# Row statistics of the attention inputs moved from VectorE to GpSimd, as pairwise sums

### What is the reference?

```python
def _layernorm(x, axis=-1, eps=1e-05):
    m = jnp.mean(x, axis=axis, keepdims=True)
    v = jnp.var(x, axis=axis, keepdims=True)
    return (x - m) / jnp.sqrt(v + eps)
...
x = x + jnp.tanh(g_xattn[0]) * _L0_xattn_ref(_layernorm(x, axis=-1), ctx_2048, ctx_2048)   # 8 heads
x = x + jnp.tanh(g_ffn[0]) * _L0_ffn_ref(_layernorm(x, axis=-1), w_router, w_gate, ...)    # 16 experts, 4 a token, and a shared one
return x
```

### What does the change do?

VectorE takes the statistics of batches 0 to 2 only. For batches 3 to 15 GpSimd squares the rows, adds halves of rows and of squares until two columns are left, and works out the negated mean, the variance and its power -1/2; it does this at the end of odd steps. The load of rows and context moves to the front of SyncE's odd step.

```diff
@@ block.sync, slot @@
             def slot(s):
+                if s.q % 2 == 1 and s.before(NG - 5):
+                    load_rows(2 * s.r + 3 + s.q // 2, (s.q // 2 + 1) % 2, True)
                 if s.before(NG - 2):
                     sp.wait_ge(vm_done, s.g + 1)
                     load_values(s.q % 2, 2 * s.r + s.q // 2 + 1, s.q % 2)
...
-                if s.q % 2 == 1 and s.before(NG - 5):
-                    load_rows(2 * s.r + 3 + s.q // 2, (s.q // 2 + 1) % 2, True)
@@ block.gpsimd @@
+            def statistics_by_halves(b, j, n):
+                pool.wait_ge(x_loaded[j], 16 * n + 16)
+                pool.sem_inc(pool_waited, 1)
+                pool.wait_ge(q_lo_done, b - 1)
+                at = 10 * (b - 3)
+                half = D // 2
+                pool.tensor_tensor(xn[j][:, :], x_in[j], x_in[j], ALU.mult).then_inc(summed, 1)
+                pool.tensor_tensor(halves[:, 0, :], x_in[j][:, 0:half], x_in[j][:, half:D], ALU.add).then_inc(summed, 1)
+                pool.wait_ge(summed, at + 2)
+                pool.tensor_tensor(halves[:, 1, :], xn[j][:, 0:half], xn[j][:, half:D], ALU.add).then_inc(summed, 1)
+                for i in range(7):
+                    half //= 2
+                    pool.wait_ge(summed, at + 3 + i)
+                    pool.tensor_tensor(halves[:, :, 0:half], halves[:, :, 0:half], halves[:, :, half:2 * half],
+                                       ALU.add).then_inc(summed, 1)
+                pool.wait_ge(summed, at + 10)
+                both = halves[:, :, 0:2]
+                pool.tensor_tensor(sums[:, :], both[:, :, 0], both[:, :, 1], ALU.add).then_inc(sum_done, 1)
+                pool.wait_ge(sum_done, b - 2)
+                pool.sem_inc(pool_waited, 1)
+                pool.tensor_scalar(neg_mean[j][:, :], sums[:, 0:1], -1.0 / D, 1.0, ALU.mult, ALU.mult).then_inc(nm_done, 1)
+                pool.tensor_scalar(var_eps[:, :], sums[:, 1:2], 1.0 / D, EPS, ALU.mult, ALU.add).then_inc(ve_done, 1)
+                pool.wait_ge(nm_done, b - 1)
+                pool.tensor_tensor(mean_square[:, :], neg_mean[j][:, :], neg_mean[j][:, :], ALU.mult).then_inc(ms_done, 1)
+                pool.wait_ge(ms_done, b - 2)
+                pool.wait_ge(ve_done, b + 1)
+                pool.tensor_tensor(var_x[:, :], var_eps[:, :], mean_square[:, :], ALU.subtract).then_inc(vx_done, 1)
+                pool.wait_ge(vx_done, b - 2)
+                pool.tensor_tensor(rstd[j][:, :], var_x[:, :], expo[:, :], ALU.pow).then_inc(rstd_done, 1)
@@ block.gpsimd, prepare @@
-                deviation(b, j)
-                negative_mean(b, j)
+                if s.known() and s.g == 0:
+                    deviation(b, j)
+                    negative_mean(b, j)
@@ block.gpsimd, slot @@
                     normed(batch_late(s), 1 if s.q == 1 else 0)
+                if s.q % 2 == 1 and s.before(NG - 5):
+                    statistics_by_halves(2 * s.r + 3 + s.q // 2, (s.q // 2 + 1) % 2, s.r + 1 + s.q // 2)
@@ block.vector, slot @@
-                if prepared(s) and not first:
-                    statistics(q // 2, s.r + 1)
...
-                if prepared(s) and not first:
-                    dve.wait_ge(bn_done, 2 * s.r + q // 2 + 3)
-                    dve.sem_inc(dve_waited, 1)
-                    first_variance(2 * s.r + q // 2 + 2, q // 2)
```

More of the change, by code:

```diff
@@ L227, in gated_block @@
         neg_mean2 = sb("neg_mean2", [P, 1])
+        halves = sb("halves", [P, 2, D // 2])
+        mean_square = sb("mean_square", [P, 1])
+        sums = sb("sums", [P, 2])
+        var_x = sb("var_x", [P, 1])
         x_in, k_in = ([y_all[:, b * D:(b + 1) * D] for b in (B - n, B - n + 1)] for n in (2, 4))
@@ L271, in gated_block @@
         bn2_done, mv2_done, ve2_done, rstd2_done, yn_done = (sem(n) for n in ("bn2_done", "mv2_done", "ve2_done", "rstd2_done", "yn_done"))
+        summed, sum_done, ms_done, vx_done = (sem(n) for n in ("summed", "sum_done", "ms_done", "vx_done"))
         nm_done, nm2_done = sem("nm_done"), sem("nm2_done")
```

### What did one profiled run look like?

How to read it: one execution, slowest core, us unless ns; L and a number is a source line. 1 busy time by engine, 2 the same in 40 slices (tenths; PEclk the granted TensorE clock), 3 DMA queues, 4 the chain that set the end, 5 groups by cost and what they waited for, 6 DMA issues and landing times.

```text
span 1123.4 us, 21490 instructions
## 1 busy us (share of the span) xinstructions
PE 1094.6 (97%) x5718; PEld 738.5 (66%) x5719; DVE 811.1 (72%) x1164; ACT 529.0 (47%) x1055; POOL 569.3 (51%) x624
## 2 busy tenths in 40 slices
PE   2999999999999999999999999999999999999998
PEld 1344444444444448887888878888888888878887
DVE  5799999999999329753443566666666666649887
ACT  1588888888888731111111144444444444421110
POOL 3235544554453313057668257665845756148762
PEclk9999999999999999999999999999999999999999
DMA  8667777777776029934564166667675676433665
GB/s 225 170 182 211 219 222 207 202 236 202 212 202 187 30 77 405 375 139 165 200 222 169 66 197 216 195 182 228 183 223 180 188 222 180 139 105 104 181 195 185
DMA packets 138864, 214.34 MB, mean 191 GB/s; under 512 B 16192, under 2 KB 61760, under 8 KB 138816
## 3 DMA queue, kind: packets, MB, share of 16 engines
q1 hardware_dynamic: 108062, 131.11, 39.5%
q0 software_dynamic: 18016, 61.88, 17.6%
q10 hardware_dynamic: 12738, 20.76, 5.5%
HBM read 117.48 MB, written 91.75 MB: 186 GB/s over the span
## 4 chain that ended last, share of the span: by engine, by line
PE 63%; DVE 0%; ACT 0%; issue 0%
PE score_ps L144 21%; PE score_ps L1763 19%; PE d_ps L1789 10%; PE d_ps L1720 8%; PE o_ps L1720 3%; PE d_ps L1777 1%; PE o_ps L1777 1%; PE o_ps L1672 0%; PE o_ps L1675 0%; DVE y_all L1526 0%; PE score_ps L1684 0%; DVE th L1618 0%; PE o_ps L1692 0%; DVE hid L1623 0%; PE o_ps L1691 0%; ACT th L1379 0%
## 5 line engine op out<-in xcount | busy, mean ns | idle before, releaser
L742 DVE TENSOR_REDUCE maxima<-score_ps 128x2 f32<-128x1024 f32 x256 | 302.4, 1216 | 25.9 <-PE score_ps L856 25.7
L689 ACT ACTIVATE probs<-sb_ps 128x512 f32<-128x512 f32 x512 | 270.3, 595 | 54.8 <-PE sb_ps L883 54.5
L144 PE MATMUL score_ps<-yn_t,w_split 128*128 128x512 f32 x1056 | 254.7, 398 | 0.0
L1763 PE MATMUL score_ps<-w_split,x_split 128*128 x948 | 246.9, 398 | 0.0
L144 PEld LDWEIGHTS score_ps<-yn_t,w_split 128*128 128x128 f32 x1056 | 197.1, 188 | 51.8 <-issue 5.6
L1763 PEld LDWEIGHTS score_ps<-w_split,x_split 128*128 128x128 f32 x948 | 172.2, 188 | 32.5
L856 PE MATMUL score_ps<-places,q_stack 48*128 48x512 f32 x512 | 167.4, 482 | 22.4 <-DMA q_stack<-q_dram 17.3
L883 PE MATMUL sb_ps<-q_stack,places 50*128 50x512 f32 x512 | 172.8, 444 | 0.8 <-ACT probs L689 0.7
L1221 POOL CAST w_split<-w_raw 128x1024 fp32r<-128x1024 f32 x63 | 66.9, 1062 | 180.5 <-POOLq L1321 107.3
L1226 POOL TENSOR_TENSOR w_split<-w_raw,w_split 128x1024 fp32r<-128x1024 f32 x63 | 153.3, 2433 | 4.1
L894 PE MATMUL o_ps<-probs,v_t 128*17 128x512 f32 x1024 | 137.4, 609 | 0.0
(11 more groups left out here) (158 smaller groups left out, 1181.8 us busy)
## 6 DMA issues: line engine op xcount, KB each, us to landing
xs_dram<-zero SPq DMA_DIRECT2D x1, 20224.0 KB, 58.7
res_dram<-stage ACTq DMA_DIRECT2D x79, 256.0 KB, 2.5
places<-k_dram SPq DMA_DIRECT2D x64, 192.0 KB, 3.5
q_stack<-q_dram SPq DMA_DIRECT2D x64, 192.0 KB, 4.0
stage<-xs_dram SPq DMA_DIRECT2D x160, 64.0 KB, 2.3
h_split<-xs_dram SPq DMA_DIRECT2D x156, 64.0 KB, 2.3
w_raw<-in_L_ffn_w_gate_dram POOLq DMA_DIRECT2D x16, 512.0 KB, 4.4
w_raw<-in_L_ffn_w_up_dram POOLq DMA_DIRECT2D x16, 512.0 KB, 6.8
```

Of the source, the lines that this page charges most:

```text
L144: mm = pe.matmul(dst[i], w[:, k, f * P:(f + 1) * P], self.yn_t[:, b, k, t * self.SPAN:(t + 1) * self.SPAN], start=(k == 0 and n == 0), sto ...
L689: act.activation(probs_of(s.q, c)[:, head(j)[2], :], sb_ps[:, bank_of_score(s, e), :], ACT.Exp, scale=SCALE).then_inc(exp_done, 1)
L742: dve.tensor_reduce(maxima[q % 2][:, :].rearrange("p (h u) -> p u h", u=8)[:, u, :], sa_ps[:, pair_of_unit(q, g, u), :, :], AX_X, ALU.max) ...
L1763: mm = pe.matmul(gu_ps[j], x_split[j][:, b, k, :], w_split[:, bass.ds(at + (a * 3 * ex.PIECE + k * 2 * FE), 2 * FE)], start=(n == 0), stop ...
```

### What were the times without the change?

| | before |
|---|---|
| median time | 1124.58 us |
| profiled execution: time, span | 1125.15 us, 1123.4 us |
| granted TensorE clock | 1.00 |
| busy PE, VectorE, ScalarE, GpSimd, whole span | 1094.6, 811.1, 529.0, 569.3 us |
| in 196 to 302 us (attention, 106 us): PE, VectorE, ScalarE, GpSimd | 106.0, 100.4, 93.8, 53.0 us |

### Faster or slower?

Change in run time: +3.7%.

| | before | after |
|---|---|---|
| median time | 1124.46 us | 1166.01 us (1162.93 to 1169.94, 4 runs) |
| ratio | 1 | 1.0369, 95% interval 1.0354 to 1.0384 |
| profiled execution: time, span | 1125.15, 1123.4 us | 1164.98, 1163.2 us |
| granted TensorE clock, mean | 1.00 | 0.975 |
| TensorE's transposes of maxima, 3rd to 29th | 54.90 to 343.58 us | 54.27 to 383.67 us |

What follows compares the result with a forecast made beforehand. The prediction took VectorE to set the attention part's pace, with GpSimd's late split stalling TensorE 2.0 us in 13 double steps, +26 us. Less some regained stall it took +1.7 each, +22 us: 1146 us, range 1126 to 1160.

Steps and rivals of the forecast that it cites:

- VectorE sets the pace, its relief is worth 11 us if nothing else ends last: Attention part: VectorE's maxima fill 92.3 of 106 us; dropping its statistics for 13 batches frees 13 x 0.855 = 11 us.
- some of the stall is regained, as VectorE has less to do: Double steps: VectorE's lighter load wins back part of TensorE's stall; with earlier rows considered too, +26 us became +22.
- the chance that the rows come earlier: Input rows there at 211.2 us would leave an excess of only 0.2 to 0.4 us a double step, +5 us.
- The chain on GpSimd takes 7.8 us: GpSimd's added squares, shrinking sums and last small operations, with handovers, take 7.8 us in all, ahead of the splits.
- The rows land at about 213: Input rows, loaded behind the stack load issued at 208.90, land at about 213 us, after GpSimd is free at 211.2.
- Late by so much in each of 13 double steps: The late split stalls TensorE in each of 13 double steps: 2.0 us, +26 in all, taken as +1.7 each, +22.
- The split of the maxima comes late: GpSimd's split of the next maxima, behind sums and yn's split, ends at 223.4, 2.0 us late for TensorE's transpose.

### Why was the prediction wrong?

The kernel became slower by 41.5 us, from 1124.5 to 1166.0; 1146, with 1126 to 1160, was forecast. The side was right, and so was the path: rows, sums, splits, TensorE's transpose. Wrong were the engine that sets the pace, the time at which the rows land, and the even spread over the double steps, and the clock was missing.

**The main cause.** GpSimd's sums need rows whose load SyncE can issue only behind the stack load of the step before, which waits for the store of the queries that GpSimd has just prepared; and on GpSimd, behind the sums, stand the split of yn, the split of the maxima and the preparation of the next queries. That closes a ring of 25.65 us in the mean, where TensorE's two steps take 22.2. 13 rounds with transposes of maxima 25.3 us apart instead of 22.2 make 40.7 us. It is shown by one edit: the same kernel with the load alone issued half a round earlier, first in the even steps, takes 1124.83 us (ratio to the kernel before 1.0008, 0.9998 to 1.0018), with every added sum still on GpSimd; the sums by themselves cost nothing that was measured. Of the 25.65 us, 1.6 are a wait for ScalarE's scaled output, which comes from TensorE; the other 24.1 need no late TensorE. That is the round that was measured, 24.0 us, when GpSimd split the maxima before yn and this wait went away, and that kernel took 1145.02 us. So about half of the 41.5 us is the ring by itself, and the other half hangs on the order of the two splits, that is on TensorE's waits for the maxima and what follows from them.

**"VectorE sets the pace, its relief is worth 11 us if nothing else ends last": failed.** With the statistics left out and nothing put in their place the kernel took 1123.69 us, ratio 1.0002 (0.9991 to 1.0012). VectorE was busy 100.4 of 106 us, but TensorE was busy in all 106.0, and the waits between the two run in both directions; this points to TensorE for the step of 11.1 us, but no run took work off TensorE. In the changed kernel two undisturbed steps without these statistics, between the transposes at 105.48, 116.55 and 127.63 us, are 11.07 and 11.08 us long, as in the kernel before. That step cost little, since the forecast put the late split against the old dates. But for "some of the stall is regained, as VectorE has less to do", and for the chance that the rows come earlier, the forecast took 26 us down to 22, and neither came.

**"The chain on GpSimd takes 7.8 us": right in total, by luck.** It took 7.65 us in the mean. But the terms that were written down, twice 0.73, 2.4, 1.3 and 3.4, add up to 8.6; with 8.6 the forecast split would have been 2.8 us late and not 2.0. The seven shrinking sums took 2.86 us with their handovers, where 2.4 were put, and the rest behind them 2.2, where 3.4 were put for it and all handovers. 256 columns took 0.73 us as estimated; the squares, with one tile as both inputs, 1.04 instead of 1.3. GpSimd's two-input operations took 222 ns for 16 columns and 1285 ns for 512, 2.1 ns a column. The Trainium skill, page "GPSIMD Engine Reference", section "3.1 Elementwise", gives about 2.6 cycles an element for an addition of two tensors; at the 1.2 GHz it lists for this engine an estimate is 2.2 ns a column, and the trace agrees.

**"The rows land at about 213": too early, the term that was mis-sized.** That was 7.0 us after the last part of the queries (205.97). Measured, the sums began 4.05 + 4.23 = 8.3 us after it in the mean: 4.05 us to the issue of the load, right behind the stack load, and 4.23 from there to the first sum, with GpSimd waiting for the rows in 11 of 13 rounds. With 8.3, 7.65 and 2.45 us (the two splits, where a round has both) the split ends at 224.4, 3.0 us after the old transpose of 221.4, and 13 times 3.0 are 39 us, close to the 40.7 measured; the forecast had 2.0 and 26 us, and went down to 22.

**The clock: a term that was missing.** In one round of the changed kernel TensorE had waited 1.05 us for the split when the granted clock fell from 1.00 to 0.50 for about 6 us, that is from 2.4 to 1.2 GHz: 0.59, 0.50 and 0.50 in the three stretches of 2 us from 220 us on. There were seven such falls, and over 54 to 380 us the clock was 0.92 in the mean. The 40.7 us lie on TensorE as follows: 16.1 are its waits for the split, all ahead of the transposes of even steps, and 19.6 lie ahead of the transposes of odd steps, which waited for no split; the other 5 are in the even steps too. All of these 19.6 are in the seven odd steps behind a fall, 12.5 to 15.1 us long; the other six took 11.0 to 11.1, and with the maxima split before yn, where the clock was 0.999, all 13 took 11.0 to 11.2. The Trainium skill, page "TensorE: Matmul & The Clock Gate", section "The HAM clock gate", has the same two levels and ties them to how busy the array has been; the two levels granted here agree.

The clock's share in the 41.5 us isn't settled, since a faster step would in part have ended in a longer wait for GpSimd's ring. It lengthened the ring where GpSimd waited for ScalarE's scaled output, 1.6 us in the mean of 13 rounds and about 1.0 at full clock, which would be 13 x 0.6 = 8 us; this is an argument from the trace. With the maxima split before yn the kernel took 1145.02 us, but that edit took away the wait for the split together with the falls. With eight products put in the stall the clock still fell (0.987) and the kernel took 1176.38 us, which doesn't separate the two.

**"Late by so much in each of 13 double steps": it recurred, but not in each.** The forecast had every double step 1.7 us longer. GpSimd's rounds were indeed alike, 24.8 to 27.8 us, but TensorE's double steps were not: six took 22.2 to 22.8 us, and seven, those with a fall of the clock, 26.2 to 29.9. TensorE took the excess in lumps of 4 to 8 us and ran nearly undisturbed in between.

**"The split of the maxima comes late": so it did, but it isn't what has to be put right.** Putting it before the split of yn brought 21 us back and left 21. Loading the rows earlier, but ahead of the stores, brought back 31 and left 11 (1134.97 us), since now the stack load was issued 4.9 instead of 2.9 us after the queries and the maxima's rows reached TensorE late. Loading them ahead of the whole even step brought back all.

### What carries over to other kernels?

Before work is moved to an engine that idles half the time, follow what the new work needs and what waits behind it until the path comes back to itself, and compare that round with the length of the step: here 25.65 against 22.2 us, with GpSimd busy 51% of the span before and 55% after. Issuing a load "first" in a step helps little if the same queue's order still has it behind a wait of the step before; the place that counts is the one ahead of that wait, and not ahead of stores that another engine's data hang on. An engine busy 95% of the time need not be the limit if the one that feeds it has no gap: leave the work out once, before it is moved, and see what its removal is worth.

### What did the runs show of the hardware?

In the changed kernel each of seven waits of TensorE for the split of the maxima, 1.05 to 3.46 us long, went ahead of a fall of the granted clock to half. After the shortest of them, with the transpose started at 219.09 us, the clock was 0.59 in 220 to 222 us and 0.50 in the four after; after a wait of 0.36 us, ahead of 244.67, it stayed at 1.00 up to 252 us. But the length of one wait doesn't decide it: with the maxima split before yn, TensorE waited 1.94 us for a store ahead of 152.75 us, and 1.09 ahead of 200.80, and the clock stayed at 1.00. What makes the difference no run here shows.

The added traffic of GpSimd slowed no other engine that can be seen: with the rows loaded in time and all sums on GpSimd, VectorE's maxima took 1218 ns in the mean and 1215 before, ScalarE's exponentials 594 and 595 ns.
